# Causal attention on one core: products one at a time in a written-out order, and the query maxima subtracted inside TensorE's accumulation

## The chip, the cores and the metric

One core of a Trainium2 chip runs the whole program. The metric is the device time of one execution in microseconds, the median of several. Engines are named as in the profile: PE (TensorE, with PEld for its weight loads), DVE (VectorE), ACT (ScalarE), POOL (GpSimd) and SP (SyncE, which here only issues DMAs).

## The reference, cut to what matters

Three parts follow each other on x of 4 x 1024 x 128: `x + 0.5*ffn(norm(x))`, `x + attn(norm(x))` (a linear attention and a small MLP), and the first part again. The change lies in the attention of the `ffn` part, which therefore runs twice:

```python
qkv = x @ w_qkv                                  # x: (4, 1024, 128), 16 heads of 8 columns
scores = einsum('bhqd,bhkd->bhqk', q, k) / sqrt(8)
scores = where(causal, scores, finfo.min)
attn = softmax(scores, axis=-1)                  # over all earlier keys
o = einsum('bhqk,bhkd->bhqd', attn, v)
```

All of it is float32. The maximum of each query's scores has to be subtracted before the exponential.

## The kernel before

`attention_of` computes `o` for one tag (f1 or f2). Its unit of work is a group `n`: four heads of one batch, so 4 batches x 4 groups make 16 groups per stage, and there are two stages. The four heads lie in four strips of 32 partitions. Queries and keys are split in a high and a low part, each strip holding three such 8-row parts and one extra row (`ONE_ROW`), which is 1 in the keys `ka` and 0 in the queries `qs`; in the query copy `qt` that row holds minus the query's maximum, so the scores come out with the maximum already subtracted.

Each group goes through these kinds of items (the names are those of the schedule):

- **S** (line 415): scores with the queries on the partitions, two heads at a time, into one of two PSUM "units" of two banks. DVE takes their row maxima, line 520 with the causal mask on the diagonal and line 526 without it. 24 such items per group.
- **MT** (line 427, twice per group, one for each 512 queries): the maxima, in `mcat`, are turned by four transposes into a unit, and DVE writes `qt = qs - unit` (line 538).
- **ST** (line 444): scores once more, now with the keys on the partitions and with `qt`; two heads per item, each into one of three banks. ACT takes the exponential into `pt` (line 491), and POOL clears the upper corner on diagonal tiles (lines 587 and 589). 24 items, two for each of 12 tiles (half, j), 128 to 512 columns wide.
- **PV** (line 458): the product of a tile's `pt` with the values and a column of ones, for four heads in four column strips of one bank (`SUM_BANK`). 12 products per group, each of them 8 matmul instructions. `pt` has four slots.
- **CP** (line 495) and **OT** (lines 433, 543, 546): ACT copies the sums of a half to `ot`, PE transposes them into a unit, DVE takes the reciprocal of the ones column and multiplies into `o`.
- **P** (line 398, copies on lines 475 and 476), **V** (line 405, copy on line 482): projections of the next batch, during groups 1 and 2 of a batch; **L** and **X** are DMAs on SP (lines 567, 568 and 572).

The order is one list, `SCHEDULE`, which every engine walks through; each engine acts on its own kinds and waits on counting semaphores. `schedule()` builds it from 24 rounds per group. A round holds one S item of the next group and one ST item of this one, with the same `y`, so that the S heads and the ST heads lie in complementary strips (`head_of`). `after_round` hangs the rest behind rounds. The products come in pairs, after rounds 6, 10, 14, 18, 22 and, in the next group, round 2. An S, MT or OT item may only start on PE when the unit used two items before has been emptied (`unit_done`); an ST matmul when its bank, three back, has been read (`bank_done`). Below, "step" is the stretch of one group in this list.

## Time and profile before

| what | value |
|---|---|
| time before, median of 3 runs (2681.5 to 2702.95) | 2684.07 us |
| the profiled execution's own time | 2687.36 us |
| its span in the profile | 2685.6 us |
| mean granted TensorE clock | 0.816 of 2.4 GHz |

A line of a window holds its start and end, its length, the busy microseconds of PE, PEld, DVE, ACT and POOL with the number of instructions in parentheses, then the granted TensorE clock (1.00 is 2.4 GHz, 0.50 is 1.2 GHz, a value between them is a mix of the two), the DMA share and GB/s. A line of a group holds source line, engine, operation, tiles and shapes, count, then busy us and mean ns of one, then the idle time of the engine just before them and what ended it. A line of the timeline holds start and length in us, engine, line, operation and count, and in brackets the idle time before it and what released it.

### The profile page before, as it was taken

How to read it: one execution, taken by the hardware profiler on the slowest of the kernel's cores; microseconds unless marked ns; L12 is line 12 of the kernel's file. 1: busy time of each engine (PE TensorE's matmuls, PEld its weight loads, DVE VectorE, ACT ScalarE, POOL GpSimd, SP SyncE). 2: the span in 40 equal slices, each digit the busy share in tenths (PEclk: the TensorE clock that was granted, in tenths of full speed). 3: DMA queues.
4: the chain of work that ended last, by engine and by line, in shares of the span. 5: the costliest groups of instructions: out<-in, count | busy, mean ns of one | idle time of the engine just before them, and what ended most of it. 6: DMA issues, size and time to landing. Idle time of an engine off the chain costs nothing. (4 is left out here: it accounts for less than half of the span.)

```text
span 2685.6 us, 39376 instructions
## 1 busy us (share of the span) xinstructions
PE 2313.9 (86%) x13282; PEld 1299.0 (48%) x13282; DVE 1519.2 (57%) x4741; ACT 1376.2 (51%) x2591; POOL 448.4 (17%) x679
## 2 busy tenths in 40 slices
PE   2789898989899899999944589889989879999997
PEld 1333333333367667666732233333333347777775
DVE  4666767566224787778886576666666422232332
ACT  2265656555445566656622165555655545555453
POOL 1021212111100222211222121221211110000000
PEclk9577868675689999999976587776776679999998
DMA  3211111210100000000000211121110020000001
GB/s 73 48 19 24 21 29 21 33 16 1 37 27 1 1 1 1 2 1 1 1 0 4 44 26 27 21 34 22 23 24 3 1 63 1 1 0 0 0 0 32
DMA packets 35849, 46.07 MB, mean 17 GB/s; under 512 B 7330, under 2 KB 26324, under 8 KB 35668
## 3 DMA queue, kind: packets, MB, share of 16 engines
q1 hardware_dynamic: 34448, 43.09, 8.6%
q8 instruction: 99, 1.62, 0.2%
q10 hardware_dynamic: 1220, 0.68, 0.1%
q14 instruction: 82, 0.67, 0.1%
HBM read 12.29 MB, written 2.10 MB: 5 GB/s over the span
## 5 line engine op out<-in xcount | busy, mean ns | idle before, releaser
L491 ACT ACTIVATE f_pt<-ps 128x512 f32<-128x512 f32 (+3 forms) x1536 | 654.2, 496 | 601.4 <-PE ps L444 595.3
L520 DVE CUSTOM_DVE_ANT_0 f_junk<-ps,sb_mask 128x512 bf16<-128x512 f32 (+3 forms) x1024 | 450.2, 486 | 373.0 <-PE ps L415 368.3
L444 PE MATMUL ps<-f_qt,f_ka 32*128 32x512 f32 (+3 forms) x1536 | 550.2, 530 | 46.9 <-ACT f_pt L491 43.4
L415 PE MATMUL ps<-f_ka,f_qs 32*128 32x512 f32 (+3 forms) x1536 | 376.4, 520 | 132.6 <-DMA f_ka<-f_raw 39.8
L902 PE MATMUL ps<-f_w,f_experts_h 128*128 128x128 f32 x4096 | 489.9, 279 | 0.0
L902 PEld LDWEIGHTS ps<-f_w,f_experts_h 128*128 128x128 f32 x4096 | 479.7, 195 | 17.5 <-issue 13.2
L918 ACT ACTIVATE f_experts_h<-ps,sb_fcols 128x512 f32<-128x512 f32 x512 | 334.3, 687 | 267.9 <-PE ps L816 264.3
L816 PE MATMUL ps<-sb_ft,f_w 128*128 (+1 forms) x1024 | 465.8, 600 | 4.7 <-ACT f_experts_h L918 2.5
L458 PE MATMUL ps<-f_pt,f_va 128*9 128x512 f32 (+3 forms) x3072 | 437.6, 707 | 0.0
L415 PEld LDWEIGHTS ps<-f_ka,f_qs 32*128 32x128 f32 x1536 | 168.6, 226 | 429.1 <-issue 137.7
L1143 DVE SCALAR_TENSOR_TENSOR f_experts_acc<-ps,f_experts_shares,f_experts_acc 128x128 f32<-128x128 f32 x512 | 144.0, 343 | 386.1 <-PE ps L902 386.1
L444 PEld LDWEIGHTS ps<-f_qt,f_ka 32*128 32x128 f32 x1536 | 251.1, 224 | 172.7 <-ACT f_pt L491 155.5
L526 DVE TENSOR_REDUCE f_partial<-ps 128x2 f32<-128x1024 f32 x256 | 306.3, 1219 | 27.7 <-PE ps L415 23.6
L816 PEld LDWEIGHTS ps<-sb_ft,f_w 128*128 128x128 f32 x1024 | 188.4, 193 | 201.0 <-issue 196.1
L587 POOL TENSOR_TENSOR sb_gate<-sb_cst 128x1 f32<-128x1 f32 x256 | 49.4, 193 | 1007.0 <-ACT f_pt L491 1007.0
L458 PEld LDWEIGHTS ps<-f_pt,f_va 128*9 128x9 f32 x3072 | 78.1, 106 | 226.5 <-issue 115.0
L589 POOL TENSOR_SCALAR_AFFINE_SELECT f_pt<-f_pt 128x512 f32<-128x512 f32 x256 | 163.1, 637 | 34.7 <-issue 0.9
L918 ACT ACT_TABLE_LOAD x69 | 88.5, 1283 | 90.8 <-PE ps L816 46.3
L1168 POOL TENSOR_TENSOR f_experts_pr<-f_experts_feat,f_experts_vx 128x1152 f32<-128x1152 f32 x32 | 88.4, 2782 | 82.4 <-DVE f_experts_feat L1113 79.1
L1174 POOL TENSOR_TENSOR f_experts_gs<-f_experts_ze,sb_rows 128x512 f32<-128x512 f32 x16 | 20.4, 1274 | 466.9 <-DVE f_experts_ze L778 466.9
L762 ACT ACTIVATE f_experts_sds<-f_experts_ves 128x4 f32<-128x4 f32 x64 | 13.1, 205 | 134.8 <-DVE f_experts_ves L771 134.6
L1045 DVE TENSOR_TENSOR f_experts_pr<-f_experts_feat,f_experts_kv 128x1152 f32<-128x1152 f32 x32 | 75.6, 2364 | 1.1
(135 smaller groups left out, 1844.4 us busy)
## 6 DMA issues: line engine op xcount, KB each, us to landing
f_qs<-f_hi SPq DMA_DIRECT2D x256, 32.0 KB
f_ka<-f_hi SPq DMA_DIRECT2D x256, 32.0 KB
f_w<-in_L_ffn_w SPq DMA_DIRECT2D x32, 256.0 KB, 5.5
f_xt<-sb_ft SPq DMA_DIRECT2D x8, 512.0 KB, 2.9
f_qs<-f_raw SPq DMA_DIRECT2D x128, 32.0 KB
f_ka<-f_raw SPq DMA_DIRECT2D x128, 32.0 KB
sb_x<-in_L_attn_q_x SPq DMA_DIRECT2D x4, 512.0 KB, 7.5
out_dram<-sb_x SPq DMA_DIRECT2D x1, 2048.0 KB, 8.7
```

The lines of the kernel that those rows point to most:

```text
L415: last = nc.tensor.matmul(ps[:, c0:c0 + kk1 - kk0], qs[strip(h), g, i * P:(i + 1) * P], ka[strip(h), g, kk0:kk1], start=True, stop=True)
L444: nc.tensor.matmul(bank(bank_at(it, a), width), ka[strip(h), g, j * P:(j + 1) * P], qt[strip(h), n % 2, c0:c0 + width], start=True, stop=T ...
L458: last = nc.tensor.matmul(ps[STRIP * h:STRIP * h + VW1, col:col + width], va[:, j, g * G4 + h, :], pt[:, slot(n, (half, j)), h, 0:width], ...
L491: nc.scalar.activation(pt[:, slot(n, it.x), head_of(it, a), 0:width], bank(bank_at(it, a), width), ACT.Exp, scale=SCALE).then_inc(bank_don ...
L520: last = nc.vector.tensor_tensor_reduce(junk[:, it.du % 2, a, 0:width], ps[:, at + a * BANK:at + a * BANK + width], mask[:, BANK - width:B ...
L526: nc.vector.tensor_reduce(partial[:, i - 4, x, 2 * it.y:2 * it.y + 2], both, AX.X, ALU.max).then_inc(unit_done, 1)
L589: nc.gpsimd.affine_select(out=corner, in_=corner, compare_op=ALU.is_ge, fill=0.0, base=0, pattern=[[0, G4], [1, P]], channel_multiplier=-1 ...
L816: nc.tensor.matmul(bank(c), w1s[:, k, c * P:(c + 1) * P], ft[:, bass.ds(n * BANK, BANK)], start=True, stop=True).then_inc(s["up"], 1)
L902: last = nc.tensor.matmul(ps[:, col:col + P], h1[:, (k - 1) % 2, c, t * P:(t + 1) * P], w2s[:, k - 1, c, :], start=c == 0, stop=c == FC - 1)
L918: nc.scalar.activation(h1[:, k % 2, c, :], bank(c), ACT.Gelu_apprx_tanh, bias=fcols[:, k * FC + c:k * FC + c + 1]).then_inc(s["gelu"], 1)
L1143: last = nc.vector.scalar_tensor_tensor(acc[:, par, t, :], ps[:, col:col + P], ws[:, par, t, k - 1:k], acc[:, par, t, :], ALU.mult, ALU.add)
L1168: nc.gpsimd.tensor_tensor(pr1[:, t % 2, :, :, :], fk.to_broadcast([P, H, HD, VW]), v.to_broadcast([P, H, HD, VW]), ALU.mult).then_inc(s["o ...
```

## The change

The order of a step is written out as `STEP`, a list of 72 entries; the first number says for which group an item is (1 the next one, -1 the one before). Products stand singly. QUEUE, the order of the tiles, stays as it was. MT becomes four ordinary matmuls of `mcat` with minus the identity and a fifth one, 128 rows and 512 columns, that adds `qs` times the identity in the same accumulation; ACT copies the result to `qt`. For OT, ACT copies the 4 x 4 x 9 used columns of the unit to `sums`; once per batch (item NO) DVE takes one reciprocal of 128 columns and POOL one product of 1024 columns into `o`. `unit_done` becomes two semaphores, one for each unit, as units are now emptied by two engines, and `partial` is doubled. The functions that go away stand in the listing above.

```diff
+STEP = [
+    (1, "S", (5, 1), 0), (1, "S", (7, 0), 0), (0, "ST", (0, 0), 0), (-1, "PV", 1, 6), (1, "S", (4, 0), 1),
+    (0, "ST", (0, 0), 1), (-1, "PV", 1, 3), (1, "S", (4, 1), 0), (0, "ST", (0, 1), 0), (1, "S", (2, 0), 1),
+    (0, "ST", (0, 1), 1), (1, "S", (5, 1), 1), (-1, "PV", 1, 7), (-1, "CP", 1, 0), (0, "ST", (0, 2), 0),
+    (0, "P0", 0, 0), (0, "MT", 1, 0), (1, "S", (3, 0), 1), (0, "ST", (0, 2), 1), (0, "PV", 0, 0), (0, "ST", (0, 3), 0),
+    (1, "S", (3, 0), 0), (0, "ST", (0, 3), 1), (1, "S", (6, 1), 1), (0, "ST", (1, 0), 0), (0, "P1", 0, 0),
+    (0, "PV", 0, 1), (0, "ST", (1, 0), 1), (1, "S", (6, 0), 1), (0, "V0", 0, 0), (0, "V1", 0, 0), (-1, "OT", 0, 0),
+    (0, "ST", (1, 4), 0), (1, "S", (4, 1), 1), (1, "S", (7, 1), 1), (0, "ST", (1, 4), 1), (0, "PV", 0, 2),
+    (1, "S", (2, 0), 0), (0, "ST", (1, 1), 0), (0, "PV", 0, 3), (0, "CP", 0, 0), (0, "P2", 0, 0), (-1, "OT", 1, 0),
+    (0, "ST", (1, 1), 1), (1, "S", (7, 1), 0), (0, "PV", 1, 0), (0, "ST", (1, 5), 0), (1, "S", (0, 0), 0),
+    (1, "S", (1, 0), 0), (0, "ST", (1, 5), 1), (1, "S", (5, 0), 0), (0, "ST", (1, 2), 0), (1, "S", (4, 0), 0),
+    (0, "PV", 1, 4), (1, "S", (7, 0), 1), (0, "ST", (1, 2), 1), (0, "PV", 1, 1), (0, "ST", (1, 6), 0),
+    (1, "S", (0, 0), 1), (0, "ST", (1, 6), 1), (1, "S", (1, 0), 1), (1, "S", (6, 0), 0), (0, "ST", (1, 3), 0),
+    (0, "PV", 1, 5), (0, "ST", (1, 3), 1), (1, "S", (5, 0), 1), (0, "PV", 1, 2), (0, "P3", 0, 0), (0, "ST", (1, 7), 0),
+    (1, "S", (6, 1), 0), (1, "MT", 0, 0), (0, "ST", (1, 7), 1),
+]
+QUEUE = [x for _, kind, x, y in STEP if kind == "ST" and y]
+FINAL = {half: [x for x in QUEUE if x[0] == half][-1] for half in range(2)}
+FIRST_MAXIMA = [(x, y) for _, kind, x, y in STEP if kind == "S"][0]
+LAST_MAXIMA = [(x, y) for _, kind, x, y in STEP if kind == "S"][-1]
+LAST_LOW = [(x, y) for _, kind, x, y in STEP if kind == "S" and x[0] < 4][-1]
...
-    for n in range(GROUPS):
+    for d, kind, x, y in STEP:
+        if kind in ("S", "MT") and d == 1:
+            order.append((0, kind, x, y))
+    for n in range(GROUPS + 1):
+        g, more = n % NG, n < GROUPS - NG
         if n + 3 < GROUPS:
             order.append((n + 3, "L", 0, 0))
-        for r in range(ROUNDS):
-            if n + 1 < GROUPS:
-                order.append((n + 1, "S", *MAXIMA[r]))
-            order.append((n, "ST", QUEUE[r // 2], r % 2))
-            order += after_round(n, r)
-    n = GROUPS - 1
-    order += [(n, "PV", *QUEUE[-2]), (n, "PV", *QUEUE[-1]), (n, "CP", 1, 0), (n, "OT", 1, 0)]
+        for d, kind, x, y in STEP:
+            if kind[0] == "P" and kind != "PV":
+                if g == 1 and more:
+                    order.append((n, "P", *divmod(int(kind[1]), 2)))
+            elif kind == "V0":
+                if g == 2 and more:
+                    order.append((n // NG + 1, "V", 0, 0))
+            elif kind == "V1":
+                if g == 0 and n < GROUPS:
+                    order.append((n // NG, "V", 1, 0))
+                    if more:
+                        order.append((n // NG + 1, "X", 0, 0))
+            elif 0 <= n + d < GROUPS:
+                order.append((n + d, kind, x, y))
+                if kind == "OT" and (x, (n + d) % NG) == (1, NG - 1):
+                    order.append((n + d, "NO", 0, 0))
...
+LOW_UNIT = {it.n: it.du for it in SCHEDULE if it.kind == "S" and (it.x, it.y) == LAST_LOW}
+SUMS_UNIT = {(it.n, it.x): it.du for it in SCHEDULE if it.kind == "OT"}
...
+            def emptied(eng, du):
+                eng.wait_ge(unit_done[du % 2], du // 2 + 1)
...
-                            pe.wait_ge(unit_done, it.du - 1)
+                            emptied(pe, it.du - 2)
...
-                                pe.wait_ge(unit_done, it.du - 4)
+                                emptied(pe, LOW_UNIT[n])
...
+                            c0 = unit_at(it)
                             for t in range(4):
-                                c0 = unit_at(it) + t * P
-                                last = nc.tensor.transpose(ps[:, c0:c0 + P], mcat[:, 4 * it.x + t, :], ident)
+                                nc.tensor.matmul(ps[:, c0 + t * P:c0 + t * P + P], mcat[:, 4 * it.x + t, :], minus[:, :],
+                                                 start=t == 0, stop=False)
+                            last = nc.tensor.matmul(ps[:, c0:c0 + BANK], unity[:, :], qs[:, g, BANK * it.x:BANK * it.x + BANK],
+                                                    start=False, stop=True)
                             last.then_inc(unit_full, 1)
...
-                                pe.wait_ge(unit_done, MAXIMA_UNIT[n, half] + 1)
+                                emptied(pe, MAXIMA_UNIT[n, half])
...
+                        elif it.kind == "MT":
+                            at = unit_at(it)
+                            act.wait_ge(unit_full, it.du + 1)
+                            if it.x == 0 and n >= 2:
+                                act.wait_ge(bank_full, BEGUN[n - 2])
+                            nc.scalar.activation(qt[:, n % 2, it.x * BANK:(it.x + 1) * BANK], ps[:, at:at + BANK],
+                                                 ACT.Copy).then_inc(unit_done[it.du % 2], 1)
+                        elif it.kind == "OT":
+                            b, g = divmod(n, NG)
+                            act.wait_ge(unit_full, it.du + 1)
+                            if b and (g, it.x) == (0, 0):
+                                act.wait_ge(normed, b)
+                            at = unit_at(it)
+                            turned = ps[:, at:at + BANK].rearrange("p (t h c) -> p t h c", t=4, h=G4)
+                            nc.scalar.activation(sums[:, 4 * it.x:4 * it.x + 4, G4 * g:G4 * g + G4, :], turned[:, :, :, 0:VW1],
+                                                 ACT.Copy).then_inc(unit_done[it.du % 2], 1)
...
+                    nc.vector.tensor_copy(unity[:, :], ident)
+                    nc.vector.tensor_scalar(minus[:, :], ident, -1.0, None, ALU.mult)
...
-                        if it.du is None:
+                        if it.kind == "NO":
+                            b = it.n // NG
+                            emptied(dve, SUMS_UNIT[it.n, 1])
+                            nc.vector.reciprocal(rs[:, :, :], sums[:, :, :, HD]).then_inc(inverse, 1)
+                        if it.kind != "S":
                             continue
...
-                                        dst = partial[:, i - 4, x, h:h + 1]
+                                        dst = partial[:, n % 2, i - 4, x, h:h + 1]
...
-                        elif it.kind == "MT":
-                            if it.x == 0 and n >= 2:
-
-                                dve.wait_ge(bank_full, BEGUN[n - 2])
-                            cols = slice(it.x * BANK, (it.x + 1) * BANK)
-                            nc.vector.tensor_tensor(qt[:, n % 2, cols], qs[:, n % NG, cols].bitcast(F32), ps[:, at:at + BANK],
-                                                    ALU.subtract).then_inc(unit_done, 1)
-                        elif it.kind == "OT":
-                            b, g = divmod(n, NG)
-                            turned = ps[:, at:at + BANK].rearrange("p (t h c) -> p t h c", t=4, h=G4)
-                            nc.vector.reciprocal(rs[:, it.x, :, :], turned[:, :, :, HD])
-                            dve.drain()
-                            t0 = b * TB + 4 * it.x
-                            nc.vector.tensor_tensor(
-                                o[:, t0:t0 + 4, g * 32:g * 32 + 32].rearrange("p t (h c) -> p t h c", h=G4), turned[:, :, :, 0:HD],
-                                rs[:, it.x, :, :].rearrange("p t (h a) -> p t h a", a=1).to_broadcast([P, 4, G4, HD]),
-                                ALU.mult).then_inc(unit_done, 1)
...
+                        elif it.kind == "NO":
+                            b = it.n // NG
+                            pool.wait_ge(inverse, b + 1)
+                            nc.gpsimd.tensor_tensor(
+                                o[:, b * TB:(b + 1) * TB, :].rearrange("p t (h c) -> p t h c", h=H), sums[:, :, :, 0:HD],
+                                rs[:, :, :].rearrange("p t (h a) -> p t h a", a=1).to_broadcast([P, TB, H, HD]),
+                                ALU.mult).then_inc(normed, 1)
```

## Rows read from the trace of the kernel before

**Rows 1.** The page, parts 1 and 2: busy time of each engine; granted clock.
```profile
PE 2313.9 (86%) x13282; PEld 1299.0 (48%) x13282; DVE 1519.2 (57%) x4741; ACT 1376.2 (51%) x2591; POOL 448.4 (17%) x679
...
PEclk9577868675689999999976587776776679999998
```

**Rows 2.** Windows: the two attention stages (columns as explained above).
```profile
99.00:724.00 625.00, 564.10 (x3390) 226.46 (x3390) 385.87 (x1193) 352.71 (x828) 120.76 (x266) 0.71 0.13 20
1531.00:2161.00 630.00, 566.04 (x3392) 225.44 (x3390) 385.56 (x1195) 352.58 (x828) 120.76 (x266) 0.72 0.13 20
```

**Rows 3.** Line 444 in either stage: duration ns min/median/max, first and last start us.
```profile
L444 PE MATMUL ps<-f_qt,f_ka x768: 321/492/792, 99.0 to 724.3; 32*128 32x512 f32 x96, 32*128 32x384 f32 x32, 32*128 32x256 f32 x32, 32*128 32x128 f32 x32
...
L444 PE MATMUL ps<-f_qt,f_ka x768: 321/492/792, 1531.5 to 2161.3; 32*128 32x512 f32 x96, 32*128 32x384 f32 x32, 32*128 32x256 f32 x32, 32*128 32x128 f32 x32
```

**Rows 4.** Windows of one step at full clock and one at half clock.
```profile
442.00:475.00 33.00, 28.86 (x217) 11.63 (x216) 25.80 (x80) 24.91 (x59) 11.77 (x21) 1.00 0.00 1
622.00:665.00 43.00, 40.59 (x212) 15.69 (x212) 25.79 (x80) 21.52 (x50) 6.74 (x17) 0.54 0.01 1
```

**Rows 5.** Groups by form in the step at full clock, 442 to 475 us.
```profile
L491 ACT ACTIVATE f_pt<-ps 128x128 f32<-128x128 f32 x8 | 1.8, 279 | 2.1 <-PE ps L444 2.1
...
L538 DVE TENSOR_TENSOR f_qt<-f_qs,ps 128x512 fp32r<-128x512 f32 x2 | 1.4, 686 | 0.7 <-PE ps L427 0.7
...
L495 ACT ACTIVATE f_ot<-ps 128x512 f32<-128x512 f32 x2 | 1.2, 605 | 0.0
...
L546 DVE TENSOR_TENSOR sb_o<-ps,f_rs 128x128 f32<-128x128 f32 x2 | 0.6, 292 | 0.1
L543 DVE RECIPROCAL f_rs<-ps 128x16 f32<-128x16 f32 x2 | 0.5, 252 | 0.1
```

**Rows 6.** Timeline of the same step: products, and ScalarE behind them.
```profile
445.73 2.46 ACT L491 ACTIVATE f_pt<-ps 128x128 f32<-128x128 f32 x6 [1.25 <-PE ps L444]
...
448.40 1.26 PE L458 MATMUL ps<-f_pt,f_va 128*9 128x512 f32 x16
...
450.65 1.61 ACT L491 ACTIVATE f_pt<-ps 128x384 f32<-128x384 f32 x4 [1.23 <-PE ps L444]
...
455.83 1.46 ACT L491 ACTIVATE f_pt<-ps 128x128 f32<-128x128 f32 x4 [0.87 <-PE ps L444]
...
458.35 1.09 ACT L491 ACTIVATE f_pt<-ps 128x512 f32<-128x512 f32 x2 [1.05 <-PE ps L444]
...
459.91 0.84 PE L458 MATMUL ps<-f_pt,f_va 128*9 128x256 f32 x16
```

**Rows 7.** Windows that hold the clock at one level each.
```profile
303.60:307.00 3.40, 3.40 (x27) 0.70 (x23) 0.78 (x4) 1.13 (x4) 1.78 (x2) 0.54 0.00 0
307.00:337.70 30.70, 26.30 (x198) 11.05 (x194) 24.82 (x74) 23.47 (x55) 9.64 (x17) 1.00 0.13 19
...
477.40:511.50 34.10, 33.32 (x175) 14.80 (x167) 18.11 (x62) 15.35 (x36) 4.99 (x12) 0.50 0.30 44
```

**Rows 8.** Timeline of TensorE in the step at half clock, 477 to 511 us.
```profile
482.62 2.32 PE L458 MATMUL ps<-f_pt,f_va 128*9 128x512 f32 x16
484.87 1.11 PE L427 MATMUL ps<-sb_cst,f_mcat 128*128 128x128 f32 x4
...
501.76 0.79 PE L415 MATMUL ps<-f_ka,f_qs 32*128 32x512 f32 x2
...
503.46 3.67 PE L405 MATMUL ps<-sb_wqkv,f_xt 128*128 128x64 f32 x16
...
507.69 3.60 PE L458 MATMUL ps<-f_pt,f_va 128*9 128x512 f32 x16
```

**Rows 9.** The page, part 5: an elementwise product on GpSimd.
```profile
L1168 POOL TENSOR_TENSOR f_experts_pr<-f_experts_feat,f_experts_vx 128x1152 f32<-128x1152 f32 x32 | 88.4, 2782 | 82.4 <-DVE f_experts_feat L1113 79.1
```

**Rows 10.** Timeline of the end of the first attention stage.
```profile
728.35 0.26 DVE L543 RECIPROCAL f_rs<-ps 128x16 f32<-128x16 f32 x1 [13.44 <-PE ps L433]
728.68 0.29 DVE L546 TENSOR_TENSOR sb_o<-ps,f_rs 128x128 f32<-128x128 f32 x1
```

62 lines of the change are left out of this document (13 added, 49 removed).

## Prediction, made before the changed kernel was run

> **What bounds the kernel now.** I read the page first [rows 1]: PE is busy 86% of the span, and its granted clock is mixed, 0.5 to 0.9 where attention runs and 0.9 to 1.0 in the expert layers of the second ffn part. The change touches attention alone, so the windows of its two stages come next [rows 2]. They last 625 and 630 us for 16 steps each (the first and last starts of line 444 bound them [rows 3]), so a step takes 39.06 or 39.4 us, mean 39.2. The granted clock there is 0.71 and 0.72. Only 1.0 and 0.5 are granted, so the half clock holds for 2 x (1 - 0.715) = 57% of the time, 22.3 us of a step.
>
> Two windows of about one step show what the clock is worth [rows 4]. At full clock a step takes 33 us, with PE busy 28.9, DVE 25.8 and ACT 24.9: no engine is full, and the step is paced by engines waiting on each other across two units and three banks. At mostly half clock it takes 43 us with PE busy 40.6: there PE is the bound. Check: 33 + (43 - 33) x 22.3/39.5 (the second window is at half clock for 2 x 0.46 x 43 = 39.5 us) = 38.6, against 39.2.
>
> At full clock the waits cluster behind products. A pair of them keeps PE for 0.84 us (384 columns together) to 1.26 us (640 columns) [rows 6], 1.64 ns per column and 0.21 us for the burst itself, so 1.9 us for a pair of 512. ScalarE, with at most three filled banks, runs dry meanwhile: idle 1.25, 1.23, 0.87 and 1.05 us ahead of its next exponentials [rows 6], mean 1.10; 8.1 us of idling per step in all (33 - 24.9 [rows 4]).
>
> The clock is told by two kinds of stretches [rows 7]. In one the full clock holds for 30.7 us, between stretches at half clock. In the other the half clock holds for 34.1 us although pairs of narrow and middling products run in it, of 2.32 us for instance; it rises after the pair of 3.60 us at its end [rows 8]. So half clock ends after a long dense burst of products. A single product of 512 columns is half of such a pair, about 1.8 us.
>
> **The change part by part.**
>
> *DVE.* It loses two subtractions of 686 ns, two reciprocals of 252 ns and two products of 292 ns per step [rows 5], 2.5 us, and keeps 23.3 of 33 us. As it is no bound this pays only where PE waits for a unit; I count nothing for it by itself. If ScalarE's waits were not there it would be worth at most these 2.5 us.
>
> *ScalarE.* It gains two copies of 128x512 from PSUM, 605 ns each as line 495's, and two of 144 columns; the nearest row is 279 ns for 128 columns [rows 5], so 0.29. Together 1.8 us, busy 26.7 us at full clock. The strided copy is not in the trace: bounds 0.28 (128 columns) and 0.6 us (512).
>
> *PE.* Four transposes of the maxima take 1.11 us at half clock [rows 8]; four matmuls of the same shape I take at the same price. If a float32 operand is passed in two instructions each as in line 405 (sixteen narrow matmuls in 3.67 us, so eight in 1.8 [rows 8]), MT costs 0.7 us more at half clock; below, nothing is saved. The added matmul has 512 columns; at one column per cycle, my estimate from line 458's slope (1.64 ns per column for two instructions of each of four heads), it takes 0.21 us at full and 0.43 us at half clock. Twice a step: 0.4 and 0.9 us. Bounds: 0 (it hides in a wait) and 0.79 us, what a pair of 512-column S matmuls lasts from start to end at half clock [rows 8]. Six bursts become twelve; each further burst costs at most its fixed 0.21 us, and as part of that lies under waits I take 0.1: 0.6 us a step, bounds 0 and 1.3.
>
> The trace shows that fixed 0.21 us per burst of products [rows 6]. The Trainium skill ("TensorEngine Tiling (Array Packing)", Key Properties) says that changing the tiling mode drains TensorE, and S and ST use row strips where PV uses column strips, so this rule speaks against single products. With a full 0.21 us at both ends of the six further bursts it would be 2.5 us a step instead of 0.6, and 61 us over 32 steps.
>
> *Pairing.* Before, each S stands beside an ST in complementary strips. In `STEP` that holds for 17 of 24; the others run alone. At half clock a pair of 512 lasts 0.79 us [rows 8]; the part that no longer overlaps I take as 0.2 us on average for seven, 1.2 to 1.4 us; bounds 0 and 7 x 0.79 = 5.5 us. At full clock it lies under ScalarE's time.
>
> *Single products at full clock.* If a burst lasts 0.85 us less, ScalarE's idling of 1.10 behind it becomes 0.25, but twice: 0.5, so 0.6 saved for each of six pairs, 3.6 us of 8.1. Step = busy 26.7 + idle 4.5 = 31.2, plus 0.2 for the part of PE's extra 1.0 us that falls before an exponential: **31.4 us** against 33. Ends: 26.7 (ScalarE without idling) and 34.8 (today's step, ScalarE's 1.8 in full).
>
> *Step at half clock.* PE bound: 43 + 0.9 + 0.6 + about 1.0 of pairing = **45.5 us**; ends 41 and 50. So one us at half clock costs (45.5 - 31.4)/45.5 = 0.31 us.
>
> *Time at half clock.* I place it by the list. The six steps with projections (one in each of three batches, twice) have a P matmul pair at entries 15, 25, 41 and 67, between which products fill the rest; such steps are the ones that run at full clock today, and I give them 3 us at half clock. The first and the last steps of a stage lack a neighbour and stay at half clock, 36 us of it in four steps. In the 22 others the products (0,1) at entry 26 and (1,0) at entry 45 have only 256 and 128 columns between them: the clock falls there. It can rise on the wide ones at entries 53 and 56, or 63, 66 and the MT at 70, which have one S/ST round between them. From entry 36 to 56 at 0.6 us each is 12 us, to 70 it is 20 us, and some steps fall early too, around entry 12: 20 us as the likeliest. Mean (6x3 + 4x36 + 22x20)/32 = 18.8 us, against 22.3.
>
> *Sum.* 31.4 + 0.31 x 18.8 = 37.2 us a step; 32 x (39.2 - 37.2) = 64 us less. Off the steps: at the end of each stage DVE's reciprocal and product, 0.26 + 0.29 us [rows 10], are replaced by a copy (0.3), a reciprocal of 128 columns (0.4) and a POOL product of 1024 columns, at 2782 ns for 1152 [rows 9] 2.5 us, with two semaphore hops: 3 us more, twice, 6 us. Inside a stage the same POOL product (6 times) stands before masks that are not due yet. DMAs are the same ones at the same places but for P ending later in its step; no term. So 64 - 6 = 58 us off the profiled execution's 2687.4 us: 2629, and as this stands 3.3 us over the median 2684.1, **2625 us**.
>
> **Rivals.**
>
> *A, slower: the clock stays down.* Single products never form the dense burst that ended the half clock [rows 8]. For it: 34 us at half clock with bursts of 2.3 us in them [rows 7, 8]. Against it: the wide products stand close, and the new MT is matmul work. All 26 steps without projections then take 45.5 us, the six others 31.4 + 0.9 = 32.3: mean 43.0, 32 x 3.8 = 122 us more, plus 6: about 2810. It decides from the point where a step has more than (39.2 - 31.4)/0.31 = 25 us at half clock.
>
> *B, the clock stays up.* Evenly spread products leave no stretch without them, so it falls rarely: 5 us in the 22 steps, mean 7.9. For it: steps with projections manage this now [rows 7]. Against it: the narrow products in entries 27 to 44. 31.4 + 2.4 = 33.8 us, 173 us less, plus 6: about 2517.
>
> *C, ScalarE takes the wait over.* It works in order. A unit with MT or OT is emptied only after the exponentials ahead of it, up to a pair of 0.545 us each (1.09 us for two [rows 6]); behind it PE holds back the next S but one, and everything after that. Half of the four waits paid in full are 2.2 us: 33.6 + 5.8 = 39.4 us a step, with the ends 6 + 6 us more: about 2696. For it: ScalarE becomes the busiest engine. Against it: it idles 8 us today.
>
> **How the numbers follow.** The forecast has 0.50, with a range of its own of 2585 to 2665; A 0.15, B 0.20, C 0.15. A measurement of this kernel tells about 1% from no change, 27 us. Nine tenths of the forecast and B are faster by more than that, 0.67 with a little of C's edge; same 0.17 (C above all); slower 0.16 (A and a trace of C). For 8 in 10 the range takes in nearly all of B and C: 2510 to 2720; A is left out.
>
> **What would show it.** Right: stages of about 595 us; granted clock in them near 0.75; a step at full clock near 31.4 us with ScalarE busy near 26.7 and idle behind single bursts 0.2 to 0.3 us; DVE's busy time down by 2.5 us a step. A shows as a granted clock under 0.65, B as one above 0.88, C as PE idle ahead of S released by ScalarE's copy of an MT or OT unit. Wrong altogether: stages shorter or longer while clock and step at either clock stay.

## The result, and the profile after

The changed kernel takes 2401.82 us, the median of four runs (2396.84 to 2414.21), where the kernel before took 2687.01 (2681.5 to 2702.95): a ratio of 0.8937, with a 95% interval of 0.8884 to 0.899. It is 285 us faster; the forecast was 59 us, and its range ended at 2510. Executions of one kernel scatter by some 2%, the longer ones with a lower granted clock, and every ratio here is taken between the faster ones of both kernels, so it can lie a little off the quotient of two medians. The profiled execution took 2405.49 us, with a span of 2403.8 us and a mean granted clock of 0.921 (before: 0.816).

The page of after, parts 1 and 2, beside [rows 1]: PE has 320 instructions more and 223 us less busy time, and the clock digits of both stages are 7 to 9, but for the slices in which they begin (5 and 6), where they were 5 to 8.

```profile
PE 2091.3 (87%) x13602; PEld 1257.1 (52%) x13602; DVE 1466.6 (61%) x4561; ACT 1424.4 (59%) x2719; POOL 462.7 (19%) x687
...
PEclk9599999987899999999966669899999799999998
```

The windows of the two stages of after, beside [rows 2], and the first and last start of ST (line 453), which bound them, beside [rows 3]:

```profile
101.00:585.00 484.00, 451.31 (x3535) 201.28 (x3533) 358.37 (x1098) 377.05 (x892) 126.77 (x269) 0.95 0.16 26
1394.00:1876.00 482.00, 450.89 (x3532) 203.76 (x3532) 358.33 (x1098) 376.57 (x891) 126.77 (x269) 0.95 0.16 26
```

```profile
L453 PE MATMUL ps<-f_qt,f_ka x768: 215/467/792, 101.3 to 584.7; 32*128 32x512 f32 x96, 32*128 32x384 f32 x32, 32*128 32x256 f32 x32, 32*128 32x128 f32 x32
...
L453 PE MATMUL ps<-f_qt,f_ka x768: 215/462/792, 1394.2 to 1876.0; 32*128 32x512 f32 x96, 32*128 32x384 f32 x32, 32*128 32x256 f32 x32, 32*128 32x128 f32 x32
```

By these starts the stages last 483.4 and 481.8 us, before 625.3 and 629.8: 290 us less. The remaining stretches are 8 us longer: 2.3 ahead of the first stage, 2.3 between the last ST of the first stage and the first ST of the second (807.2 to 809.5), 3.5 behind the second (524.3 to 527.8). So the whole gain is in the stages. Within them the clock stands at 0.95.

Two steps of after that hold the full clock, one with projections and one without, beside the first window of [rows 4]:

```profile
132.80:164.20 31.40, 29.93 (x229) 12.91 (x229) 23.97 (x74) 26.57 (x64) 11.73 (x20) 1.00 0.01 1
...
193.70:221.50 27.80, 25.86 (x220) 11.43 (x221) 23.47 (x74) 22.46 (x55) 6.66 (x16) 1.00 0.24 36
```

The reader is to see the ACT column: 26.6 us in the step that projects queries and keys for the next batch, 22.5 in the other. The step of [rows 4] was of the first sort too (ACT 24.9, POOL 11.77 there and 11.73 here); ordinary steps have 6.66 on POOL.

The prices of the new instructions, from the groups by form of the ordinary step (193.7 to 221.5 us), beside [rows 5]:

```profile
L433 PE MATMUL ps<-f_minus,f_mcat 128*128 128x128 f32 x16 | 2.3, 288 | 0.0
...
L511 ACT ACTIVATE f_qt<-ps 128x512 fp32r<-128x512 f32 x2 | 1.2, 598 | 1.4 <-PE ps L435 1.4
L435 PE MATMUL ps<-f_qs,f_unity 128*128 128x512 f32 x2 | 1.0, 478 | 0.0
...
L521 ACT ACTIVATE f_sums<-ps 128x144 f32<-128x144 f32 x2 | 0.6, 302 | 0.0
```

And its timeline, of MT, the products and ScalarE behind them, beside [rows 6]:

```profile
194.16 0.62 PE L467 MATMUL ps<-f_pt,f_va 128*9 128x256 f32 x8
194.24 2.13 ACT L500 ACTIVATE f_pt<-ps 128x512 f32<-128x512 f32 x4 [0.38 <-PE ps L453]
...
195.32 1.05 PE L467 MATMUL ps<-f_pt,f_va 128*9 128x512 f32 x8
...
196.84 1.64 ACT L500 ACTIVATE f_pt<-ps 128x384 f32<-128x384 f32 x4 [0.46 <-PE ps L453]
...
197.74 0.41 PE L467 MATMUL ps<-f_pt,f_va 128*9 128x128 f32 x8
...
198.45 1.16 PE L433 MATMUL ps<-f_minus,f_mcat 128*128 128x128 f32 x8
...
199.36 0.47 PE L435 MATMUL ps<-f_qs,f_unity 128*128 128x512 f32 x1
...
199.88 0.60 ACT L511 ACTIVATE f_qt<-ps 128x512 fp32r<-128x512 f32 x1 [0.36 <-PE ps L435]
```

A burst of one product lasts 0.41 to 1.05 us, and ScalarE idles 0.38 and 0.46 us behind such bursts, where it idled 0.87 to 1.25 behind pairs. Four matmuls of the maxima are eight instructions here. The four transposes that they replace, at full clock in before, within the step of [rows 4]:

```profile
449.59 0.65 PE L427 MATMUL ps<-sb_cst,f_mcat 128*128 128x128 f32 x4
```

For what follows I took from each trace the start of the first ST of each group and the stretches at half clock, which gives 16 steps per stage (the last one up to its last ST), each with its length and its time at half clock. A straight line through the 28 steps that are neither first nor last of a stage gives a length at full clock and a price of a us at half clock. Before: 34.0 us and 0.25, with 716 us at half clock in both stages together. After: 91 us at half clock; 25 of its 32 steps hold the full clock throughout and last 31.4 (projections of queries and keys), 29.5 (half of the values), 27.8 (ordinary) or 30.2 us (the other half of the values), but for the very last, which has no scores of a next group (25.8 us); the line gives 29.4. By the line, 32 x (34.0 - 29.4) = 147 us of the gain is the step itself, and the rest, 143 us, is half-clock time that went (1255 - 32 x 34.0 = 167 us of the stages before, 965 - 32 x 29.4 = 24 us now).

This split is not sharp, as one line does not keep the kinds of steps apart. In before each of the ten ordinary steps has 26 to 35 us at half clock and the six with projections of queries and keys 2 to 15, so kind and clock change together. With one price and a length for each of the four kinds, the same 28 steps of before give 32.9 us in the mean and 0.30 a us at half clock, those of after 29.5: then the step gave 109 us and the clock 181. Either way both parts are large; which is the larger is not shown.

### The profile page after: what moved, and what is told of

The parts are those of the page before. It is cut to its first block and busy times, and to the rows that moved or that the text cites. A ratio compares the mean times of both kernels' runs of the same rounds, so it can differ in the third digit from the quotient of the medians.

```text
span 2403.8 us, 39914 instructions
## 1 busy us (share of the span) xinstructions
PE 2091.3 (87%) x13602; PEld 1257.1 (52%) x13602; DVE 1466.6 (61%) x4561; ACT 1424.4 (59%) x2719; POOL 462.7 (19%) x687
## 5 line engine op out<-in xcount | busy, mean ns | idle before, releaser
L500 ACT ACTIVATE f_pt<-ps 128x512 f32<-128x512 f32 (+3 forms) x1536 | 657.1, 496 | 151.6 <-PE ps L453 142.4
L553 DVE CUSTOM_DVE_ANT_0 f_junk<-ps,sb_mask 128x256 bf16<-128x256 f32 (+3 forms) x1024 | 447.8, 487 | 218.6 <-PE ps L420 213.0
L453 PE MATMUL ps<-f_qt,f_ka 32*128 32x512 f32 (+3 forms) x1536 | 425.5, 447 | 39.6 <-ACT f_pt L500 38.3
L420 PE MATMUL ps<-f_ka,f_qs 32*128 32x512 f32 (+3 forms) x1536 | 337.5, 449 | 73.3 <-DMA f_ka<-f_raw 39.8
L453 PEld LDWEIGHTS ps<-f_qt,f_ka 32*128 32x128 f32 x1536 | 199.9, 188 | 288.6 <-ACT f_pt L500 254.3
L467 PE MATMUL ps<-f_pt,f_va 128*9 128x512 f32 (+3 forms) x3072 | 337.9, 514 | 6.1 <-ACT f_ot L504 5.9
L420 PEld LDWEIGHTS ps<-f_ka,f_qs 32*128 32x128 f32 x1536 | 151.4, 194 | 199.2 <-issue 56.9
L511 ACT ACTIVATE f_qt<-ps 128x512 fp32r<-128x512 f32 x64 | 38.2, 598 | 131.8 <-PE ps L435 131.6
L467 PEld LDWEIGHTS ps<-f_pt,f_va 128*9 128x9 f32 x3072 | 47.0, 89 | 109.2 <-ACT f_pt L500 68.8
```

Source lines behind the costliest of these rows:

```text
L420: last = nc.tensor.matmul(ps[:, c0:c0 + kk1 - kk0], qs[strip(h), g, i * P:(i + 1) * P], ka[strip(h), g, kk0:kk1], start=True, stop=True)
L453: nc.tensor.matmul(bank(bank_at(it, a), width), ka[strip(h), g, j * P:(j + 1) * P], qt[strip(h), n % 2, c0:c0 + width], start=True, stop=T ...
L467: last = nc.tensor.matmul(ps[STRIP * h:STRIP * h + VW1, col:col + width], va[:, j, g * G4 + h, :], pt[:, slot(n, (half, j)), h, 0:width], ...
L500: nc.scalar.activation(pt[:, slot(n, it.x), head_of(it, a), 0:width], bank(bank_at(it, a), width), ACT.Exp, scale=SCALE).then_inc(bank_don ...
L553: last = nc.vector.tensor_tensor_reduce(junk[:, it.du % 2, a, 0:width], ps[:, at + a * BANK:at + a * BANK + width], mask[:, BANK - width:B ...
```

## The experiments

All runs but before use the new machinery (two unit semaphores, doubled `partial`) and differ in the list and in who subtracts; what the machinery does alone was not run. "Half clock" is the time at the lower clock in both stages of the profiled execution (those of e5 and k2 were longer than their medians, with spans of 2823 and 2584 us); "step" is the length at full clock by the line, and behind it by the fit that keeps the kinds apart; ratios are to the kernel before on the same chip, which took 2675 to 2679 us.

| run | order of a step | MT and OT | us | ratio (95%) | stages, sum | half clock | step | step, kinds apart |
|---|---|---|---|---|---|---|---|---|
| before | rounds, pairs | old | 2687 | 1 | 1255 | 716 | 34.0 | 32.9 |
| after | the list | new | 2402 | 0.894 (0.888 to 0.899) | 965 | 91 | 29.4 | 29.5 |
| e1 | rounds, pairs | new | 2669 | 1.002 (0.996 to 1.007) | 1232 | 518 | 34.9 | 33.3 |
| e2 | the list | old | 2473 | 0.923 (0.914 to 0.932) | 1039 | 351 | 29.0 | 28.9 |
| e5 | rounds, singles | old | 2812 | 1.038 (1.029 to 1.047) | 1390 | 1117 | 36.0 | 34.1 |
| e6 | rounds, singles | new | 2667 | 0.995 (0.991 to 0.999) | 1229 | 454 | 34.5 | 34.1 |
| e3 | the list, pairs | new | 2942 | 1.093 (1.086 to 1.100) | 1504 | 1048 | 37.3 | 37.2 |
| e4 | the list, strips not matched | new | 2459 | 0.919 (0.914 to 0.924) | 1008 | 95 | 30.6 | 30.8 |
| f1 | S and ST of rounds, rest of the list | new | 2450 | 0.913 (0.908 to 0.918) | 1017 | 166 | 30.6 | 30.4 |
| f2 | S and ST of the list, rest of rounds | new | 2851 | 1.068 (1.062 to 1.073) | 1395 | 828 | 36.7 | 35.4 |

### The two halves of the change (e1, e2), and single products alone (e5, e6)

e1 writes the 24 rounds with their pairs in the form of the list. In e5 and e6 each product stands alone, one behind every second round. e2 (with the list) and e5 have MT and OT as before, so DVE subtracts, takes the reciprocal and multiplies:

```diff
 STEP = [                       # e1
-    (1, "S", (5, 1), 0), (1, "S", (7, 0), 0), (0, "ST", (0, 0), 0), (-1, "PV", 1, 6), (1, "S", (4, 0), 1),
-    (0, "ST", (0, 0), 1), (-1, "PV", 1, 3), (1, "S", (4, 1), 0), (0, "ST", (0, 1), 0), (1, "S", (2, 0), 1),
...
+    (1, "S", (3, 0), 0), (0, "ST", (0, 0), 0), (1, "S", (3, 0), 1), (0, "ST", (0, 0), 1), (1, "S", (0, 0), 0),
+    (0, "ST", (0, 1), 0), (-1, "PV", 1, 3), (-1, "PV", 1, 7), (0, "MT", 1, 0), (1, "S", (0, 0), 1),
...
 STEP = [                       # e5 and e6
+    (1, "S", (3, 0), 0), (0, "ST", (0, 0), 0), (1, "S", (3, 0), 1), (0, "ST", (0, 0), 1), (-1, "PV", 1, 3),
+    (1, "S", (0, 0), 0), (0, "ST", (0, 1), 0), (0, "MT", 1, 0), (1, "S", (0, 0), 1), (0, "ST", (0, 1), 1),
+    (-1, "PV", 1, 7), (1, "S", (2, 0), 0), (0, "ST", (0, 2), 0), (-1, "CP", 1, 0), (1, "S", (2, 0), 1),
...
                             for t in range(4):     # e2 and e5
-                                nc.tensor.matmul(ps[:, c0 + t * P:c0 + t * P + P], mcat[:, 4 * it.x + t, :], minus[:, :],
-                                                 start=t == 0, stop=False)
-                            last = nc.tensor.matmul(ps[:, c0:c0 + BANK], unity[:, :], qs[:, g, BANK * it.x:BANK * it.x + BANK],
-                                                    start=False, stop=True)
+                                c0 = unit_at(it) + t * P
+                                last = nc.tensor.transpose(ps[:, c0:c0 + P], mcat[:, 4 * it.x + t, :], ident)
```

> The rounds of the kernel before, with the products in pairs, but the new MT and OT (four matmuls and the added one, copies on ScalarE, one reciprocal and product per batch). Theory 1 (where the products stand sets the clock, and the clock sets the time): the attention stages keep a granted clock near 0.72, and the time stays within 50 us of before, 2640 to 2700. Rival 2 (the new MT is the cause: work that counts for the clock, VectorE relieved of 2.5 us a step): clock near 0.9 in the stages, under 2500 us.

> The list of the changed kernel, but MT and OT as before: transposes, subtraction, reciprocal and product on VectorE. Theory 1: clock in the stages above 0.85, the time within 60 us of the changed kernel, 2400 to 2460. Rival 2: clock near 0.72, over 2600 us.

> The rounds of the kernel before and its MT and OT, and only the products split: product q behind round 5+2q, the last two behind rounds 1 and 3 of the next step. Theory 1: clock in the stages above 0.85 and some 200 us less than before, near 2480. Rival 3 (the spread alone is not enough, the order of the S and ST entries in the list matters): clock under 0.8, over 2580 us. Rival 4 (my rival A: single products never raise the clock): slower than before.

> The rounds with single products, as in the run that was slower than before, but with the new MT and OT. If the new MT's matmuls hold the clock up: clock in the stages above 0.85 and the step near its full-clock value there, 36 us, so about 2600. If the clock needs dense products, it stays below 0.7 and the time near 2800.

Measured: 2669.42, 2472.59, 2812.08 and 2667.09 us (before, measured beside them, 2677.79, beside e6 2677.13). With the old MT and OT the list gives 205 us; the new MT and OT in the old rounds give nothing that can be measured, and in the list they give 71 us more. Single products in the places of the rounds are no gain: with the old MT they are 3.8% slower than before (some 100 us), with the new one they are level (0.995). With machinery, MT and OT the same, the order alone is worth 265 us (e6 against after). So what helps is not that products stand singly, but where all of it stands. None of the four came out as expected in full: e1 had the expected time with a higher clock, e2 was 13 us beyond its range at a clock of 0.83, e5 was slower instead of faster, as its rival 4 had it, and e6 lay between its two cases (clock 0.78 and 0.85). Windows of the stages of e5, then of e1:

```profile
100.00:788.70 688.70, 618.92 (x3384) 230.02 (x3384) 391.78 (x1193) 356.87 (x829) 120.62 (x266) 0.61 0.11 19
1595.20:2296.70 701.50, 633.67 (x3383) 233.69 (x3383) 391.72 (x1193) 357.04 (x828) 120.61 (x266) 0.59 0.11 18
```

```profile
100.30:711.00 610.70, 547.31 (x3545) 240.31 (x3545) 353.61 (x1103) 374.16 (x890) 127.16 (x269) 0.80 0.13 21
1518.70:2139.60 620.90, 557.23 (x3545) 241.01 (x3545) 353.77 (x1103) 373.67 (x890) 127.21 (x269) 0.78 0.13 21
```

e5 looks like rival A, at 0.61 and 0.59 and 2812 us; that A's figure was 2810 is a coincidence, as A was worked out for another list. Nor does e5 bear out A's reason: e6 has the same single products in the same places and 454 us at half clock instead of 1117. What differs is who subtracts. In all three orders the new MT and OT take away half-clock time (716 to 518, 1117 to 454, 351 to 91 us), while the step at full clock, with the kinds apart, is longer by 0.4, 0.0 and 0.6 us. In e1 the clock rises from 0.71 to 0.80: 198 us less at half clock, worth some 48 us at 0.24; the step at full clock is by the line 0.9 us longer, 29 us over 32 steps. What is left is within the uncertainty.

### Pairs in the list (e3), and strips that do not match (e4)

e3 moves the products together by twos, near their places in the list. e4 gives every S the other two heads, so that no neighbouring S and ST lie in complementary strips where they did before (17 places); seven that did not match before then do:

```diff
     (1, "S", (4, 1), 0), (0, "ST", (0, 1), 0), (1, "S", (2, 0), 1),      # e3
+    (-1, "PV", 1, 3), (-1, "PV", 1, 7),
     (0, "ST", (0, 1), 1), (1, "S", (5, 1), 1), (-1, "CP", 1, 0), (0, "ST", (0, 2), 0),
...
-    (1, "S", (5, 1), 0), (1, "S", (7, 0), 0), (0, "ST", (0, 0), 0),      # e4
+    (1, "S", (5, 1), 1), (1, "S", (7, 0), 1), (0, "ST", (0, 0), 0),
```

> The changed kernel with the twelve products put back in six pairs, each pair near the middle of the places of its two; everything else is unchanged. Theory 1: the clock in the stages falls to 0.7 to 0.8 and the time rises by 120 to 220 us, to 2520 to 2620. Rivals 2 and 3: it stays above 0.88 and the time within 60 us of 2402.

> The changed kernel with y flipped in every S entry, so that an S and the ST beside it lie in the same strips instead of complementary ones. If pairing in complementary strips matters, a step grows by 17 x 0.2 us at full clock or more: at least 100 us slower than 2402. If PE is no bound at full clock: within 40 us.

e3 took 2942.10 us, the slowest of all, far beyond what was expected either way. It tests one placement of pairs, one entry later than in the rounds, and not pairs as such. Its page has ScalarE idle for 580.6 us ahead of exponentials until the scores of PE are done, where the page of after has 142.4 us. But the page of before, some 260 us faster, has 595.3, so this idling does not tell e3 from before. I had taken it that the products free the `pt` slots too late for ScalarE; no such wait is to be seen, as every one of these waits ends with an ST and none with a product. Why this order is so slow (1048 us at half clock, and a step of 37 us at full clock) was not found. The lines of e3, then of before:

```profile
L558 ACT ACTIVATE f_pt<-ps 128x512 f32<-128x512 f32 (+3 forms) x1536 | 650.0, 496 | 589.7 <-PE ps L511 580.6
```

```profile
L491 ACT ACTIVATE f_pt<-ps 128x512 f32<-128x512 f32 (+3 forms) x1536 | 654.2, 496 | 601.4 <-PE ps L444 595.3
```

e4 took 2459.27 us, 57 more than after, at the same half-clock time (95 and 91 us). Its ordinary steps at full clock last 29.2 instead of 27.8 us. So ten matches fewer (7 for 17) cost 1.4 us a step at full clock, where I had counted the matching as hidden under ScalarE. The time lies between the two cases expected.

### Which part of the list (f1, f2)

In f1, S and ST alternate as in the rounds, and each other entry stands behind as many ST entries as in the list. f2 is the reverse: S and ST as in the list, each other entry where e6 has it (but MT(0), which stays at the end):

```diff
 STEP = [                       # f1
+    (1, "S", (3, 0), 0), (0, "ST", (0, 0), 0), (-1, "PV", 1, 6), (1, "S", (3, 0), 1), (0, "ST", (0, 0), 1),
+    (-1, "PV", 1, 3), (1, "S", (0, 0), 0), (0, "ST", (0, 1), 0), (1, "S", (0, 0), 1), (0, "ST", (0, 1), 1),
...
 STEP = [                       # f2
+    (1, "S", (5, 1), 0), (1, "S", (7, 0), 0), (0, "ST", (0, 0), 0), (1, "S", (4, 0), 1), (0, "ST", (0, 0), 1),
+    (-1, "PV", 1, 3), (1, "S", (4, 1), 0), (0, "ST", (0, 1), 0), (0, "MT", 1, 0), (1, "S", (2, 0), 1),
...
```

> The changed kernel with the S and ST entries of the rounds (strictly alternating, S in the old order), and every other entry of the list at its place by the number of ST entries before it. Theory 5 (how S and ST entries are interleaved by their cost sets the full-clock step): a step at full clock of 33 us or more, over 2600 us. Theory 6 (the places of MT, OT, CP and the products set it): within 60 us of 2402.

> The complement: the S and ST entries of the list, the products, CP, OT, P and V where the rounds with single products have them; only the early MT stays at its place in the list, as it has to follow the last low S. Theory 5: within 60 us of 2402. Theory 6: over 2600 us.

f1 took 2449.69 us, f2 2850.62, both on the side of theory 6. f1 and e6 share every S and ST and differ in the rest alone: that is 217 us, by 3.9 us a step at full clock (3.7 with the kinds apart; some 120 us) and by 288 us less at half clock. The list's own order of S and ST adds the last 48 us, and with the rest in the places of the rounds it harms (f2 is 184 us above e6). How a badly placed entry costs time at full clock is to be seen in an ordinary step of e6, its timeline from 1804 us:

```profile
1814.41 0.50 PE L511 MATMUL ps<-f_qt,f_ka 32*128 32x512 f32 x2
1814.84 0.66 PE L500 MATMUL ps<-sb_cst,f_ot 128*128 128x128 f32 x4
1814.95 1.23 DVE L617 TENSOR_REDUCE f_partial<-ps 128x2 f32<-128x1024 f32 x1 [0.52 <-PE ps L478]
1815.04 1.08 ACT L558 ACTIVATE f_pt<-ps 128x512 f32<-128x512 f32 x2 [1.01 <-PE ps L511]
1816.01 0.30 ACT L579 ACTIVATE f_sums<-ps 128x144 f32<-128x144 f32 x1
1816.23 0.50 PE L478 MATMUL ps<-f_ka,f_qs 32*128 32x512 f32 x2 [0.73 <-DVE f_partial L617]
...
1816.77 1.22 DVE L617 TENSOR_REDUCE f_partial<-ps 128x2 f32<-128x1024 f32 x1 [0.60 <-PE ps L478]
1816.81 3.11 ACT L558 ACTIVATE f_pt<-ps 128x512 f32<-128x512 f32 x6 [0.50 <-PE ps L511]
```

OT takes a unit between two S items whose maxima are long reductions of 1.23 us. The next S waits 0.73 us for that reduction to empty its unit, the ST behind it is late, and ScalarE has idled 1.01 and idles 0.50 us more. PE, DVE and ACT all stand in turn, with no engine full: 31.8 us for this step, where f1 needs 29.1 for one that has no projections either.

### Which entry (h1 to h4, k1, k2)

Each of these is f1 with some entries moved to where e6 has them:

| run | entry: number of ST entries ahead of it in f1, then in this run |
|---|---|
| h1 | OT(1) 13, 9; OT(0) 10 of the next step, 17 of its own |
| h2 | MT(1) 5, 3; MT(0) 23, 12 |
| h3 | PV(0,1) 9, 8; PV(0,2) 12, 10; PV(0,3) 13, 12; PV(1,4) 17, 16; PV(1,5) 21, 20; PV(1,6) 1 of the next step, 24 of its own; CP(1) 4, 5 |
| h4 | P 5, 9, 13, 22, then 6, 10, 14, 18; V0 10, 14; V1 10, 8 |
| k1 | of h3 only PV(0,1), PV(0,2), PV(0,3) |
| k2 | of h3 only PV(1,4), PV(1,5), PV(1,6), CP(1) |

For example, in h3 and k1:

```diff
     (0, "ST", (0, 3), 1),
+    (0, "PV", 0, 1),
...
     (0, "ST", (1, 0), 0),
...
-    (0, "PV", 0, 1),
```

> The alternating order of the run at 2450 us, with only OT moved to where the rounds have it, 4 ST entries behind its CP instead of 9 to 21. If an OT close behind its CP, among the wide S items, is what lengthened the rounds' full-clock step (30 against 34 us): a step at full clock over 32 us and over 2520 us. If not: within 40 us of 2450.

> The same alternating order with only MT moved to where the rounds have it: the first behind round 11 of the step before, the second behind round 2. If MT's place lengthened the rounds' step or lowers the clock there: over 2520 us. If not: within 40 us of 2450.

> The same alternating order with only the products and CP moved to where the rounds with single products have them: five of the twelve products come one or two ST entries earlier, and all stand between tiles. If the places of the single products to within an entry decide: over 2520 us and a clock in the stages under 0.88. If not: within 40 us of 2450.

> The same alternating order with only the projections P and V moved to where the rounds have them. They are in half of the steps only, so at most those steps grow: within 40 us of 2450 if their place is of no weight, over 2500 if it is.

> The alternating order of the run at 2450 us with only the three narrower products of the first half, (0,1), (0,2) and (0,3), one, two and one ST entries earlier (behind 8, 10 and 12 of them instead of 9, 12 and 13). Theory 7: the clock falls where wide products are far apart and the narrow ones between them lie badly, as at ST entry 10 of the slow run: most of its 270 us come from these three, so 2600 us or more and a clock in the stages under 0.88. Rival 8 (the later products and CP matter, by stalls): within 50 us of 2450.

> The complement: those three stay, and the four products of the second half and the CP that the slow run had elsewhere are moved by one ST entry. Theory 7: within 60 us of 2450. Rival 8: 2600 us or more.

| run | us | ratio (95%) | above f1 | half clock | step | step, kinds apart |
|---|---|---|---|---|---|---|
| f1 | 2449.69 | 0.913 (0.908 to 0.918) | | 166 | 30.6 | 30.4 |
| h1, OT | 2483.88 | 0.929 (0.921 to 0.937) | 34 | 176 | 31.2 | 30.8 |
| h2, MT | 2528.11 | 0.944 (0.936 to 0.952) | 78 | 268 | 31.3 | 31.3 |
| h3, products | 2720.67 | 1.016 (1.006 to 1.026) | 271 | 654 | 32.8 | 33.4 |
| h4, projections | 2478.31 | 0.927 (0.919 to 0.935) | 29 | 167 | 30.3 | 31.0 |
| k1, products of half 0 | 2525.15 | 0.944 (0.938 to 0.949) | 75 | 303 | 31.0 | 30.8 |
| k2, products of half 1 | 2557.94 | 0.953 (0.947 to 0.960) | 108 | 366 | 32.3 | 32.2 |

The products are what counts. Moved by one or two ST entries, with no instruction added or taken away, they turn the gain of 8.7% into a loss of 1.6% (0.6 to 2.6). h1 and h4 stay within 40 us of f1, as was expected if the places of OT and of the projections are of no weight, though their intervals and f1's do not overlap; h2 and h3 are beyond 2520. One step of h3 that falls, and one that does not; then two steps of f1, of the same two sorts (with and without V):

```profile
183.20:195.40 12.20, 9.81 (x86) 4.24 (x83) 8.78 (x37) 8.32 (x22) 4.14 (x10) 1.00 0.36 53
195.40:226.10 30.70, 28.57 (x141) 12.34 (x141) 14.42 (x35) 14.30 (x32) 2.48 (x6) 0.50 0.20 30
227.10:258.50 31.40, 26.13 (x222) 10.64 (x219) 23.58 (x74) 22.57 (x56) 6.62 (x16) 1.00 0.18 26
```

```profile
174.40:204.60 30.20, 27.79 (x236) 12.54 (x237) 23.52 (x76) 23.23 (x57) 6.74 (x17) 1.00 0.33 49
523.00:552.10 29.10, 25.77 (x221) 10.61 (x221) 23.47 (x74) 22.57 (x55) 6.65 (x16) 1.00 0.01 1
```

In h3 the clock falls at 195.4 us, as V begins. The timelines of that place, h3 first, then f1:

```profile
192.75 0.83 PE L525 MATMUL ps<-f_pt,f_va 128*9 128x384 f32 x8
...
193.52 0.72 PE L511 MATMUL ps<-f_qt,f_ka 32*128 32x512 f32 x3
...
194.79 0.50 PE L511 MATMUL ps<-f_qt,f_ka 32*128 32x512 f32 x1 [0.55 <-ACT f_pt L558]
...
195.28 3.58 PE L468 MATMUL ps<-sb_wqkv,f_xt 128*128 128x64 f32 x16
...
198.90 0.60 ACT L549 ACTIVATE f_va<-ps 128x512 f32<-128x512 f32 x1 [2.68 <-PE ps L468]
```

```profile
183.65 0.83 PE L525 MATMUL ps<-f_pt,f_va 128*9 128x384 f32 x8
184.41 0.50 PE L478 MATMUL ps<-f_ka,f_qs 32*128 32x512 f32 x2
184.41 0.52 PE L511 MATMUL ps<-f_qt,f_ka 32*128 32x512 f32 x2
184.92 2.00 PE L468 MATMUL ps<-sb_wqkv,f_xt 128*128 128x64 f32 x16
```

In f1 one S and one ST item stand between the product and V, which then takes 2.00 us at full clock; in h3 two of each do, PE idles 0.55 us for ScalarE among them, V takes 3.58 us at half clock, ScalarE idles 2.68 behind it, and the half clock holds for 30.7 us. In h3, 13 of the 27 falls between the first and the last step of a stage lie at this entry, eleven of them in steps with V and two in ordinary ones. k1, which moves the same product, has six there, five of them with V, k2 none; k2 falls at entries 4, 8, 12, 13, 20 and 22 instead. Of the two theories that these last runs were to tell apart, neither holds as stated: each half costs a part, 75 and 108 us, and both together 271, 88 more than the sum. Why the two add up to more was not found.

### What the MT is worth behind the list (k3, k4)

k3 keeps the matmuls with minus the identity, but DVE adds `qs`. k4 has MT as before (transposes, and DVE subtracts) with the new OT:

```diff
                             for t in range(4):     # k3
-                                nc.tensor.matmul(ps[:, c0 + t * P:c0 + t * P + P], mcat[:, 4 * it.x + t, :], minus[:, :],
-                                                 start=t == 0, stop=False)
-                            last = nc.tensor.matmul(ps[:, c0:c0 + BANK], unity[:, :], qs[:, g, BANK * it.x:BANK * it.x + BANK],
-                                                    start=False, stop=True)
+                                c0 = unit_at(it) + t * P
+                                last = nc.tensor.matmul(ps[:, c0:c0 + P], mcat[:, 4 * it.x + t, :], minus[:, :],
+                                                        start=True, stop=True)
...
+                            nc.vector.tensor_tensor(qt[:, n % 2, cols], qs[:, n % NG, cols].bitcast(F32), ps[:, at:at + BANK],
+                                                    ALU.add).then_inc(unit_done[it.du % 2], 1)
```

> The changed kernel, but MT is only the four matmuls with minus the identity, without the added 512-column one, and VectorE adds the queries and writes them; OT as in the changed kernel. If ordinary matmuls in place of transposes are what holds the clock up beside the spread: as high a clock as the changed kernel's, 0.95 in the stages, and 2390 to 2430 us. If the 512-column matmul is needed for it: half-clock time as in the run with the old MT (350 us), near 2470.

> The changed kernel with the old MT alone (transposes, subtraction on VectorE), OT as in the changed kernel. With the run that has both old (2473 us) it separates OT: if MT is the whole difference to 2402, this is 2460 to 2480; if OT and its copies matter, 2410 to 2440.

k3 took 2457.74 us (ratio 0.920, 0.915 to 0.926), k4 2482.83 (0.928, 0.923 to 0.934), e2 2472.59, after 2401.82. OT's way gives nothing that can be told (k4 against e2). k3 matches neither case expected: its time is near the one, its half-clock time between both. The half-clock time goes 317 us (k4), 178 (k3), 91 (after). The traces of k3 and k4 are of the fastest of their four executions, k3's by 25 us under its median; by the mean clocks of their other executions, these had 60 to 100 us more at half clock (k3) and 40 to 50 (k4), which leaves the order as it is. Ordinary steps at full clock go the other way, 27.1 to 27.5, 27.4 to 27.9 and 27.8 us. So the new MT makes the undisturbed step no shorter, if anything half a microsecond longer, and pays by the clock alone. From k4 to k3 only the transposes became matmuls; from k3 to after two things change at once, the fifth matmul comes in and ScalarE instead of VectorE empties the unit, and which of them counts is not shown.

## Why the prediction was wrong

The sum was 2 us a step, 64 us, less 6. Measured are 290 less 8. Two terms failed: the time at half clock, 18.8 us a step where 2.9 came, and the step at full clock, 31.4 us where 29.4 came.

**Time at half clock: the term that failed most.** I placed 18.8 us of it in a step by reading the list; it was 91/32 = 2.9. At the price used, 0.31, the difference is 4.9 us a step, 158 us. The named falls did not come: I had the clock fall between the products (0,1) and (1,0), in 22 steps, for 12 to 20 us each. In after it falls between the first and the last step of a stage in four places, all in steps with the second half of V, at ST entries 15 to 17, for 3 to 14 us a step. The first and last steps of the stages, for which I counted 36 us each, have 10 and 13, 31 and 0. The ground for it, that half clock ends after a long dense pair [rows 7, 8], was drawn from one stretch of before. Spread products can go with a clock that stays down (e5), but whether they do changes with who subtracts (e6) and with one or two entries of the order (h3 against f1), which no row of before could show. The new MT as well, which was entered only as work added to PE, takes away half-clock time in every order tried; the prediction gave it no such term.

**The step at full clock: 31.4 forecast.** The window that I took as the model [rows 4] was a step with projections. Its counterpart in after lasts 31.40 us, ScalarE busy 26.57 (forecast 26.7) and idle 4.8 (forecast 4.5): for that step the total is met. The working behind it is not met in each part: ScalarE idled 0.38 and 0.46 us behind single bursts where 0.25 was forecast. But only six of 32 steps are of this kind. In the ordinary one ScalarE is busy 22.5 us and idle 5.3: 27.8. The row that could have told me is [rows 2]: ScalarE's 352.7 us over 16 steps are 22.0 a step, not 24.9. With 29.4 us in the mean in place of 31.4 the term grows by 2.0 x 32 = 64 us. Together 158 + 64 = 222, which with the 58 of the forecast is 280; the two profiled executions differ by 282 (2687.4 less 2405.5). That this adds up shows that no further term is large, and no more: both corrections are read from the stages of after, and the start, 39.2 us a step, was measured.

**Smaller steps.**
- DVE: 2.5 us a step less was forecast, 1.7 came ((385.9 - 358.4)/16). The new reciprocal (954 ns, three inside the first stage) and the joining of maxima (341 ns instead of 190) account for 0.3 of the other 0.8; the rest was not found. It was counted at nothing by itself, and no run takes DVE's work away alone.
- ScalarE: 1.8 us a step more forecast, (377.1 - 352.7)/16 = 1.5 measured; the copies take 598 and 302 ns (605 and 290 forecast).
- MT on PE: I took the maxima at the transposes' price. Each is two instructions, the upper bound: 1.16 us for eight and 0.47 for the fifth matmul (forecast 0.21), 1.4 us from start to end against 0.65. The page has 64 x 5 = 320 instructions more.
- Six more bursts: single ones take 0.41, 0.62, 0.83 and 1.05 us, 1.66 ns a column and 0.2 fixed, so a product of 256 and one of 128 columns take 1.03 us singly and took 0.84 as a pair [rows 6]: 0.2 us a burst where I counted 0.1. The Trainium skill ("TensorEngine Tiling (Array Packing)", Key Properties) has a change of the tiling mode drain TensorE. The price of one further burst here is 0.2 us, start and end together, not the 0.4 that I gave that rule; how much of it is a drain no run tells, and the step shrank all the same.
- Pairing: hidden at full clock, I said; e4 shows 1.4 us a step when 17 matches become 7. What the list loses of it, 7 of 24, was not measured by itself.
- The ends: 6 us forecast, 2.3 + 3.5 = 5.8 measured. The 2.3 us ahead of the first stage were not forecast.

**The rivals.** B, the clock stays up, was right about the clock (its sign, above 0.88, is met by 0.95). Its 7.9 us of half clock (8.5 by its own terms) where 2.9 came is 50 us of its miss, the 31.4 that it shares with the forecast the other 64. Its reason, evenly spread products, is not borne out: in h3 they are spread as evenly, at 654 us of half clock. A's low clock came in e5, but not in the kernel forecast. C did not show: within 140 to 560 us of after, PE waited for ScalarE's copy of an MT unit so long:

```profile
PEld ps L420 <- ACT f_qt L511: 6.0, 13, 0.5
...
PE ps L420 <- ACT f_qt L511: 3.4, 13, 0.3
```

**What stays open.** By which feature of a stretch the chip grants the clock is not settled, nor why the new MT takes half-clock time away, nor why moving both halves of the products costs more than the two singly. That the placement of the other entries (OT among long reductions, for one) makes the full-clock step longer is shown by f1 against e6 and seen in the timeline; how the 3.9 us divide among OT, MT, products and projections is not: by the line, moved alone they lengthen the step by 0.6, 0.7, 2.2 and nothing (h4's stages are 21 us longer even so). That nothing is the line's fault: with the kinds apart the four are 0.4, 0.9, 3.0 and 0.6. At full clock h4's step with projections of queries and keys lasts 34.1 us and those with values 31.1, where f1 has 32.7 (by the fit) and 30.2 to 30.5; only the ordinary steps are as short in h4 as in f1.

## What to carry to other kernels

Take the mean of a step from the busy time of the whole stage, and ask of a window that is to be a model which kind of step it holds. Where the clock is mixed, the time at half clock is a term with both signs and a wide range: an order of the work that moves a burst by one entry can be worth more than all the instructions that a change saves, so try placements on the chip rather than reason which one is dense enough. Judge a change that adds work to TensorE and takes it from others both by the undisturbed step and by the clock, as the two can go opposite ways.

## What was not expected of the hardware

- The same instructions in the same stages (3535 and 3534 on PE in the first) at 166 or at 654 us of half clock, by moving products one or two entries: f1 and h3, 2450 and 2721 us.
- The grant can repeat, and need not: f1's two stages, the second 809 us behind the end of the first, have 83.0 and 83.3 us of half clock, and all but the first of their steps agree within 0.1 us in length; in e6 the two stages have 272 and 182 us, in k1 188 and 115. Half-clock times of single traces that differ by a few tens of us are not to be told apart.
- Four matmuls of the f32 maxima with minus the identity are eight instructions of 288 ns and 1.16 us, where four transposes of the same tiles took 0.65 us.
- With everything else of the list in place, half-clock time went from 317 us (transposes, DVE subtracts) to 178 (matmuls, DVE adds) to 91 (a fifth matmul, ScalarE copies), one profiled execution each, those of the first two the fastest of four.
